# GpSimd builds the identity, whole f32 products replace split ones and filler at the turn to the experts, staged chunks reordered

## The edit

- `ident` is made on GpSimd (a memset of ones, then `affine_select`) ahead of its other constants, and is no longer loaded. The small loads `wgd`, `gains` and `cap` are issued later.
- `warm_up` and `keep_clock` are gone.
- The last LayerNorm's turned rows are copied whole to `x_last` by VectorE, and split from there. The router's logits, and the gates and ups of duo 0 and the gates of duo 1, are now plain f32 products of whole weights with `x_last`, one sequence at a time (`whole_half`): the first sequence's stand where `keep_clock` stood. Duo 0 is not split for gates and ups, duo 1 only for ups. The router isn't split.
- Duo 2's load has a slot of its own; 7 loads are issued ahead of the table instead of 9.
- `fold` chunks 0 to 3 are loaded ahead of the cross query weights, in other slots. Two halves of the low parts of `wo` go from VectorE to GpSimd. The chain that makes the mask has one operation less, and `pick_rows` and `low("wo", 2)` come behind it.

```diff
 CHUNKS = ([("wq", g) for g in range(4)] + [("wk", 0), ("wvT", 0), ("wv", 0)] + [("wo", g) for g in range(4)]
-          + [("cwk", 0), ("ctx", 0), ("cwk", 1), ("cwq", 0), ("cwq", 1), ("fold", 0), ("fold", 1), ("cwq", 2), ("cwq", 3)]
-          + [("fold", j) for j in range(2, 8)])
+          + [("cwk", 0), ("ctx", 0), ("cwk", 1), ("fold", 0), ("fold", 1), ("cwq", 0), ("cwq", 1), ("fold", 2), ("fold", 3), ("cwq", 2), ("cwq", 3)]
+          + [("fold", j) for j in range(4, 8)])
...
@@ -50,25 +50,26 @@
 SPLIT = {c: i for i, c in enumerate(SPLITS)}
 
 SLOT_OF_CHUNK = {("wq", 0): 0, ("wq", 1): 1, ("wq", 2): 2, ("wq", 3): 3, ("wk", 0): 4, ("wvT", 0): 5, ("wv", 0): 6, ("wo", 0): 7, ("wo", 1): 0,
-                 ("wo", 2): 1, ("wo", 3): 2, ("cwk", 0): 3, ("cwk", 1): 4, ("ctx", 0): 5, ("cwq", 0): 6, ("cwq", 1): 7, ("cwq", 2): 0, ("cwq", 3): 1,
-                 ("fold", 0): 2, ("fold", 1): 3, ("fold", 2): 2, ("fold", 3): 3, ("fold", 4): 2, ("fold", 5): 3, ("fold", 6): 2, ("fold", 7): 3}
-OVER_KEYS = [("cwk", 1), ("ctx", 0), ("cwq", 0), ("cwq", 1)]
+                 ("wo", 2): 1, ("wo", 3): 2, ("cwk", 0): 3, ("cwk", 1): 4, ("ctx", 0): 5, ("cwq", 0): 2, ("cwq", 1): 3, ("cwq", 2): 0, ("cwq", 3): 1,
+                 ("fold", 0): 6, ("fold", 1): 7, ("fold", 2): 6, ("fold", 3): 7, ("fold", 4): 6, ("fold", 5): 7, ("fold", 6): 6, ("fold", 7): 7}
+OVER_KEYS = [("cwk", 1), ("ctx", 0)]
...
-LOWS_DVE = [(("wq", 1), 0), (("wq", 2), 0), (("wq", 3), 0), (("wk", 0), 0), (("wk", 0), 1), (("wv", 0), 0), (("wo", 0), 0), (("wo", 0), 1), (("wo", 1), 0),
-            (("wo", 1), 1), (("wo", 2), 0), (("wo", 2), 1), (("wo", 3), 0), (("cwk", 0), 0), (("ctx", 0), 0), (("ctx", 0), 1)]
+LOWS_DVE = [(("wq", 1), 0), (("wq", 2), 0), (("wq", 3), 0), (("wk", 0), 0), (("wk", 0), 1), (("wv", 0), 0), (("wo", 0), 0), (("wo", 1), 0),
+            (("wo", 2), 0), (("wo", 2), 1), (("wo", 3), 0), (("cwk", 0), 0), (("ctx", 0), 0), (("ctx", 0), 1)]
 LOWS_POOL = [(c, i) for c in SPLITS for i in range(2) if (c, i) not in LOWS_DVE]
 LAST_LOW_DVE = {c: max([LOWS_DVE.index(x) + 1 for x in LOWS_DVE if x[0] == c], default=0) for c in SPLITS}
 LAST_LOW_POOL = {c: max([LOWS_POOL.index(x) + 1 for x in LOWS_POOL if x[0] == c], default=0) for c in SPLITS}
 GROUPS, WIDTH = 4, 32
+CHAIN = 7
...
-SLOT_OF = [0, 1, 0] + [SLOT_ORDER[d % RAW_SLOTS] for d in range(DUOS - 2)]
+SLOT_OF = [0, 1] + [SLOT_ORDER[d % RAW_SLOTS] for d in range(DUOS - 1)]
...
-LOADS_BEFORE_TABLE, LOADS_BEFORE_READS, LOADS_BEFORE_THIRD = 9, 10, 14
+LOADS_BEFORE_TABLE, LOADS_BEFORE_READS, LOADS_BEFORE_THIRD = 7, 8, 14
...
-    s["rT"] = moe.parts("rT", [P, KT, COLS])
+    s["x_last"] = moe.sb("x_last", [P, KT, TOK])
...
-            if name in ("rows2", "rows3"):
+            if name == "rows3":
+                return s["x_last"][:, :, i * P:(i + 1) * P]
+            if name == "rows2":
                 return ps[:, 0:D].rearrange("p (k n) -> p k n", k=KT)
...
                         before = max(k for k in range(d) if SLOT_OF[k] == SLOT_OF[d])
-                        sp.wait_ge(sem["gu_lo"], 2 * before + 2)
+                        if before == 0:
+                            sp.wait_ge(sem["ups_done"], 1)
+                        elif before == 1:
+                            sp.wait_ge(sem["gates_done"], 2)
+                        need(sp, sem["gu_lo"], 2 * before - 1)
                         sp.wait_ge(sem["dn_lo"], before + 1)
...
-                    if c == LASTING - 1:
+                    if chunk == ("wk", 0):
                         sp.dma_start(s["wgd"][:].rearrange("p k n -> p (k n)"), a["wgd"]).then_inc(sem["wgd_loaded"], 16)
+                    if chunk == ("wo", 1):
                         sp.dma_start(s["gains"][:], a["gains"]).then_inc(sem["gains_loaded"], 16)
...
+                def chain_over():
+                    pool.wait_ge(sem["chain"], CHAIN)
...
-                def router_low():
-                    pool.wait_ge(sem["router_hi"], 1)
-                    nc.gpsimd.tensor_tensor(s["rT"][1][:], s["router"][:], f32(s["rT"][0][:]), ALU.subtract).then_inc(sem["router_lo"], 1)
-
                 def gate_up_low(d):
-                    pool.wait_ge(sem["gu_hi"], d + 1)
+                    pool.wait_ge(sem["gu_hi"], d)
                     hi, lo = s["wgu"][d % GU_RING]
-                    for half_at in (0, HALF):
+                    for half_at in (0, HALF)[d == 1:]:
...
+                nc.gpsimd.memset(s["ident"][:], 1.0).then_inc(sem["ident_ones"], 1)
+                pool.wait_ge(sem["ident_ones"], 1)
+                nc.gpsimd.affine_select(s["ident"][:], s["ident"][:], [[-1, P]], ALU.is_equal, 0.0, base=0, channel_multiplier=1).then_inc(sem["ident_ready"], 1)
                 nc.gpsimd.memset(s["neghalf"][:], -0.5).then_inc(sem["consts_set"], 1)
                 nc.gpsimd.memset(s["wgd_wide"][:], 0.0).then_inc(sem["wide_zero"], 1)
                 pool.wait_ge(sem["consts_set"], 1)
-                norm(0), norm(1), low("wq", 1), low("wq", 2), widen_gates(), low("wq", 3), low("wv", 0), low("wo", 3), low("cwk", 0), normalise(0)
+                norm(0), norm(1), low("wq", 1), low("wq", 2), widen_gates(), low("wq", 3), low("wv", 0), low("wo", 0), low("wo", 1), low("wo", 3), chain_over(), low("cwk", 0), normalise(0)
...
+                    if name == "rows3":
+                        act.wait_ge(sem["x_last_ready"], i + 1)
...
-                    if name == "kT":
+                    if name == "kT" and v // 2 < len(OVER_KEYS):
                         split_low_ready(act, OVER_KEYS[v // 2])
...
-                    cols = slice(0, GATE_UP if d < DUOS else KT * P)
+                    cols = slice(HALF if d == 1 else 0, GATE_UP if d < DUOS else KT * P)
...
-                act.dma_start(s["ident"][:], a["ident"]).then_inc(sem["ident_loaded"], 16)
...
                 high(("wo", 2)), high(("wo", 3)), gate_exp(), job("k", 0), high(("cwk", 0)), high(("ctx", 0)), job("k", 1), high(("cwk", 1))
-                high(("cwq", 0)), job("v", 0), job("v", 1), exp(0), high(("cwq", 1)), job("fold", 0), exp(1), squares(0), job("fold", 1), p_hi(0)
+                job("v", 0), job("v", 1), exp(0), high(("cwq", 0)), high(("cwq", 1)), job("fold", 0), exp(1), squares(0), job("fold", 1), p_hi(0)
...
-                squares(12), turned(10), exp(11), o_hi(9), squares(13), turned(11), gate_up_high(0), gate_up_high(1), squares(14), turned(12)
-                p_hi(10), exp(12), p_hi(11), turned(13), router_high(), o_hi(10), squares(15), turned(14), p_hi(12), o_hi(11), exp(13), exp(14)
-                turned(15), p_hi(13), o_hi(12), p_hi(14), exp(15), o_hi(13), job("rows3", 0), p_hi(15), o_hi(14), p_hi(16), o_hi(15), route_exp(0)
-                o_hi(16), gate_up_high(2), down_high(1), weights_out(0), job("rows3", 1), route_exp(1), silu_table(), silu(0), gate_up_high(3)
...
-                    nc.vector.tensor_tensor(job_target((name, i), 1), job_source((name, i)), f32(job_target((name, i), 0)), ALU.subtract
+                    whole = job_bank((name, i))[:, 0:D].rearrange("p (k n) -> p k n", k=KT) if name == "rows3" else job_source((name, i))
+                    nc.vector.tensor_tensor(job_target((name, i), 1), whole, f32(job_target((name, i), 0)), ALU.subtract
                                             ).then_inc(sem["job_lo"], 1)
+
+                def last_rows(b):
+
+                    dve.wait_ge(sem["job_done"], JOB[("rows3", b)] + 1)
+                    if b == 0:
+                        dve.wait_ge(sem["item_done"], len(ITEMS))
+                    nc.vector.tensor_copy(s["x_last"][:, :, b * P:(b + 1) * P],
+                                          job_bank(("rows3", b))[:, 0:D].rearrange("p (k n) -> p k n", k=KT)).then_inc(sem["x_last_ready"], 1)
...
-                    nc.vector.tensor_scalar(s["keep"][:], s["bias"][:], TINY, -1.0, ALU.is_ge, ALU.add).then_inc(sem["chain"], 1)
+                    nc.vector.tensor_scalar(s["keep"][:], s["bias"][:], TINY, -MASKED, ALU.is_ge, ALU.mult).then_inc(sem["chain"], 1)
                     nc.vector.tensor_scalar(s["bias0"][:], s["bias"][:], 0.0, None, ALU.max).then_inc(sem["chain"], 1)
                     dve.wait_ge(sem["chain"], 6)
-                    nc.vector.tensor_scalar(s["keep_neg"][:], s["keep"][:], -MASKED, None, ALU.mult).then_inc(sem["chain"], 1)
-                    dve.wait_ge(sem["chain"], 7)
-                    nc.vector.tensor_tensor(s["madd"][:], s["bias0"][:], s["keep_neg"][:], ALU.add).then_inc(sem["chain"], 1)
+                    nc.vector.scalar_tensor_tensor(s["madd"][:], s["keep"][:], MASKED, s["bias0"][:], ALU.add, ALU.add).then_inc(sem["chain"], 1)
...
-                gather_rows(), low("wk", 0), take_delta_parts(), low("wv", 0), take_delta(), pick_rows(), low("wo", 0), low("wo", 1), take_parts(), low("wo", 2)
-                clamp_gates(), key_biases(), low("wo", 3), low("cwk", 0), low("ctx", 0), mask(0), row_max(0), job("v", 0), job("v", 1), mask(1)
```

(126 more changed lines are left out.)

5 lines of the change are left out of this document (removed).

## What the kernel has to compute

```python
x = x + attn(layernorm(x))     # bias = sigmoid(q_flat @ Wg) * (v_flat @ Wd); allowed = causal & (bias > 0); o @ Wo
x = x + xattn(layernorm(x), ctx)   # q, k = rmsnorm per head; softmax(q k) v @ Wo
h = layernorm(x)
x = x + ffn(h)

# ffn
shared = jnp.dot(silu(h @ shared_gate_w.T) * (h @ shared_up_w.T), shared_down_w.T)
shared = sigmoid(h @ shared_expert_gate_w.T) * shared
probs = softmax(h @ router_w.T)
top_vals, top_idx = lax.top_k(probs, 8)
top_vals = top_vals / jnp.sum(top_vals, axis=-1, keepdims=True)
comb = jnp.zeros((T, E)).at[jnp.arange(T)[:, None], top_idx].add(top_vals)
for e in range(64):
    g, u = jnp.split(h @ gate_up_proj[e].T, 2, axis=-1)
    acc += (silu(g) * u) @ down_proj[e].T * comb[:, e][:, None]
```

## Baseline

| what | value |
|---|---|
| time, median of 3 | 209.73 us (208.98 to 210.54) |
| profiled execution | 210.66 us |
| its span, slowest core; all cores | 208.9 us; 205.3 to 208.9 us |
| TensorE (PE) busy | 195.8 us, 94% |
| VectorE (DVE), ScalarE (ACT), GpSimd (POOL) busy | 153.9, 133.9, 105.8 us |
| granted TensorE clock, all 40 slices | 9 of 10 tenths or more |
| chain that ended last, by engine | PE 76%, DVE 14%, DMA 4%, ACT 3% |
| on it, by line | three lines of `matmul3` 19% each, `s_ident<-ident` 4% |

### Its profile

The page is one execution under the profiler, slowest core; times in us unless marked ns, Lnnn a source line. Parts: engine busy times, 40 slices in busy tenths (PEclk is TensorE's granted clock), DMA queues, the critical chain, the costliest instruction groups (busy, mean ns, idle before and its releaser), DMA issues.

```text
span 208.9 us, 4058 instructions; the slowest of 8 cores (205.3 to 208.9 us)
## 1 busy us (share of the span) xinstructions
PE 195.8 (94%) x1436; PEld 179.9 (86%) x1436; DVE 153.9 (74%) x295; ACT 133.9 (64%) x313; POOL 105.8 (51%) x98
## 2 busy tenths in 40 slices
PE   2499998899999899999999999899999999999994
PEld 1289877787999688788989999899999999999993
DVE  2322789999998875888887868567885688788761
ACT  2055868797878767679899673378656546664330
POOL 2136323187337457655748430955666376577300
PEclk9999999999999999999999999999999999999999
DMA  4999991864330000160001379734899998201001
GB/s 69 307 324 299 311 310 29 298 205 108 104 93 0 0 3 0 36 279 3 2 2 29 125 215 278 286 129 90 205 233 384 257 265 243 55 15 38 2 3 50
DMA packets 11221, 29.68 MB, mean 142 GB/s; under 512 B 1280, under 2 KB 5568, under 8 KB 11200
## 3 DMA queue, kind: packets, MB, share of 16 engines
q1 hardware_dynamic: 10912, 29.21, 46.8%
q10 hardware_dynamic: 288, 0.20, 0.3%
HBM read 29.08 MB, written 0.33 MB: 141 GB/s over the span
## 4 chain that ended last, share of the span: by engine, by line
PE 76%; DVE 14%; DMA 4%; ACT 3%; issue 1%; POOL 0%; ACTq 0%; DVEq 0%
PE bank L118 19%; PE bank L120 19%; PE bank L119 19%; PE bank L1077 4%; DMA s_ident<-ident 4%; PE bank L1161 3%; PE bank L989 3%; PE bank L1091 3%; DVE s_woL L697 2%; ACT s_probs L554 2%; DVE s_nmax L731 1%; PE bank L1051 1%; DVE s_sums L761 1%; PE bank L1288 1%; DVE s_item_var L763 1%
## 5 line engine op out<-in xcount | busy, mean ns | idle before, releaser
L462 POOL TENSOR_TENSOR s_probs<-s_probs,s_rinv 128x512 f32<-128x512 f32 (+1 forms) x17 | 16.8, 989 | 24.7 <-DVE s_rinv L735 24.7
L468 POOL TENSOR_TENSOR s_item_rstd<-s_item_var,s_neghalf 128x4 f32<-128x4 f32 x16 | 16.1, 1009 | 11.7 <-DVE s_item_var L763 11.4
L622 ACT ACTIVATE s_silu<-bank 128x512 f32<-128x512 f32 x16 | 9.4, 595 | 18.9 <-PE bank L120 18.9
L118 PE MATMUL bank<-s_wdnH,s_innerL 128*128 128x256 f32 x64 | 18.2, 285 | 0.0
L119 PE MATMUL bank<-s_wdnL,s_innerH 128*128 128x256 f32 x64 | 18.1, 283 | 0.0
L120 PE MATMUL bank<-s_wdnH,s_innerH 128*128 128x256 f32 x64 | 18.1, 283 | 0.0
L817 DVE TENSOR_TENSOR s_act<-bank,s_silu 128x512 f32<-128x512 f32 x16 | 11.0, 689 | 9.1 <-PE bank L120 9.1
L829 DVE TENSOR_TENSOR bank<-s_act,s_shares 128x512 f32<-128x512 f32 x13 | 16.6, 1280 | 0.0
L810 DVE TENSOR_TENSOR s_wdnL<-s_raw,s_wdnH 128x512 fp32r<-128x512 f32 x16 | 13.6, 852 | 1.1 <-ACT s_wdnH L600 1.1
L478 POOL TENSOR_TENSOR s_wgu3L<-s_raw,s_wgu3H 128x512 fp32r<-128x512 f32 x8 | 11.1, 1409 | 6.6 <-ACT s_wgu3H L593 6.6
L478 POOL TENSOR_TENSOR s_wgu1L<-s_raw,s_wgu1H 128x512 fp32r<-128x512 f32 x8 | 11.7, 1489 | 4.7 <-ACT s_wgu1H L593 4.7
(11 more groups left out here) (259 smaller groups left out, 767.8 us busy)
## 6 DMA issues: line engine op xcount, KB each, us to landing
s_raw<-experts SPq DMA_DIRECT2D x16, 768.0 KB, 8.8
s_stage<-attn SPq DMA_DIRECT2D x16, 512.0 KB, 7.7
s_stage<-fold SPq DMA_DIRECT2D x8, 384.0 KB, 3.4
s_shares<-weight_table SPq DMA_DIRECT2D x8, 384.0 KB, 9.4
s_stage<-attn SPq DMA_DIRECT2D x2, 256.0 KB, 7.4
s_stage<-ctx SPq DMA_DIRECT2D x1, 256.0 KB, 5.2
s_raw<-shared SPq DMA_DIRECT2D x1, 256.0 KB, 4.0
s_shares<-weight_table SPq DMA_DIRECT2D x2, 128.0 KB, 3.1
```

What stands on the lines that cost most here:

```text
L118: nc.tensor.matmul(out, ll, rh, start=start, stop=False, skip_group_check=True)
L462: nc.gpsimd.tensor_tensor(probs, probs, unit_slot("rinv", u)[:, heads_of(i)].unsqueeze(2).to_broadcast(list(probs.shape)), ALU.mult).then_ ...
L468: nc.gpsimd.tensor_tensor(item_slot("item_rstd", r), item_slot("item_var", r), s["neghalf"][:], ALU.pow).then_inc(sem["item_rstd_ready"], 1)
```

## Expected

TensorE, busy 94% of the span, was taken to bound the kernel. The sum was 209.7 - 1.8 (start) - 1.0 (turn) - 0.4 (staging and mask chain) = 206.5 us, with 204.6 to 208.9 holding it 8 times in 10.

## On the chip

Faster: a run takes 0.69% less time than it did.

The changed kernel took 208.25 us in the median of 8 runs (207.56 to 208.82), the kernel before 209.64 us in the median of 8. The ratio is 0.9931, with a 95% interval from 0.9908 to 0.9954: faster by 0.7%. The forecast was 206.5 us. The median before counts one run of 222.82 us, which the ratio leaves out; the other seven have 209.56 us as their median.

The account below looks back on a forecast made before the run.

Parts of the forecast that it names:

- the start: Start: transposes wait for the 0/1 matrix's load, rows ready at 6.75 us; GpSimd making it earlier saves 1.8 of 1.98 us.
- the turn: Turn to the experts: filler's start to gates of duo 2 goes from 10.44 us to 9.4, a gain of 1.0.
- the step on the staging: Around 32 to 72 us: fold order, halves moved to GpSimd, shorter mask chain touch waits under 1 us each; gain 0.4.
- the warm-up products: At the start: they stood in a wait and give nothing by themselves.
- The strongest rival of the prediction: Slower first products without warm-up, lead lost waiting for weights, late experts: about 3 us, 212.0; over 1% slower 0.07.
- late experts: Part of the slower case: the seven loads ahead of the table bring experts late; no size of its own.

## Afterwards

### Why the prediction was wrong

The prediction was 206.5 us, the time 208.25. It had three terms: the start 1.8 us, the turn 1.0, and the new order of staging with the shorter mask chain 0.4, all as gains. What made the kernel faster is the turn to the experts (TensorE's stretch there fell from 10.43 to 9.33 us) and the earlier start (0.91 us at the first split query product); the new order of staging took 0.93 us back.

The stretches below are cut from TensorE's timeline at instructions that both kernels have, and are medians over the cores with a granted clock of 1.00 in one execution of each kernel. The first split query product is TensorE's first product of a high and a low part; it follows the whole products of the start.

**The main cause of the shortfall: the step on the staging has the wrong sign.** It counted 0.4 us for waits of under 1 us that the new order would shorten. In fact TensorE's stream from the first fold to the last grew from 27.96 to 28.89 us. The cross query chunks now arrive behind the first folds, so ScalarE splits two of them (1.04 and 1.06 us, with 0.32 us for the second one's load between) right ahead of copying the first fold's result, where before it split one, and the second fold waits until that result has left its bank. With the second of these splits moved ahead of the fourth fold's copy and nothing else, the stretch took 27.94 to 27.97 us on all six cores at full granted clock, the kernel 207.48 us in its one execution with every core at full clock; with the old order of chunks put back, and ScalarE's with it, it took 27.97 (27.95 to 28.14 on eight cores), the kernel 207.60 (again one execution). So the loads' order itself costs nothing, and the 0.7 us of waiting for a fold's load that it took away bring nothing either: the third fold comes up to 0.8 us sooner without it (5.79 us behind the first fold, against 5.79 to 6.58 before), but the fifth comes 14.1 to 14.2 us behind the first either way.

**The mask chain and the halves given to GpSimd.** From the first split query product to the first fold TensorE took 23.78 us before and after. The chain does end 1.35 us sooner (counted from the first split query product, 16.01 against 17.36), but the first mask comes no sooner (20.40 against 20.41), because two pieces of VectorE's work now stand between: `pick_rows` and both low halves of the third `wo` chunk. TensorE does get to the first fold 1.0 us sooner (22.07 us against 23.06), and waits there for the values' low part, which VectorE ends at 23.72 us as before. This is VectorE in the kernel before, core 1:

```profile
30.75 0.17 DVE L894 TENSOR_TENSOR s_m_madd<-s_m_bias,s_m_keep_neg 128x8 f32<-128x8 f32 x1
30.84 0.69 DVE L697 TENSOR_TENSOR s_woL<-s_stage,s_woH 128x512 fp32r<-128x512 f32 x1
31.44 1.77 DVE L697 TENSOR_TENSOR s_cwkL<-s_stage,s_cwkH 128x512 fp32r<-128x512 f32 x1
```

and these are VectorE and GpSimd in the kernel after, core 3:

```profile
28.73 0.17 DVE L907 SCALAR_TENSOR_TENSOR s_m_madd<-s_m_keep,s_m_bias 128x8 f32<-128x8 f32 x1
28.82 0.22 DVE L821 TENSOR_TENSOR s_pick<-s_ident 128x64 fp32r<-128x64 f32 x1
28.95 2.98 DVE L703 TENSOR_TENSOR s_woL<-s_stage,s_woH 128x512 fp32r<-128x512 f32 x3
31.85 0.68 DVE L703 TENSOR_TENSOR s_cwkL<-s_stage,s_cwkH 128x512 fp32r<-128x512 f32 x1
```

```profile
29.15 1.62 POOL L463 TENSOR_TENSOR s_cwkL<-s_stage,s_cwkH 128x512 fp32r<-128x512 f32 x1 [1.45 <-ACT s_cwkH L531]
```

What was won ahead of the chain is paid behind it. That an idle gap of VectorE ahead of the chain was at fault was my first reading, and it is refuted: with the third chunk's low part put back into that gap the stretch took 23.97 us. With all of the old staging put back, and the start, the shorter chain and the turn as changed, it took 23.57, so the operation less in the chain is worth 0.21 us there.

**The start: right mechanism, too large a term.** The load of the 0/1 matrix did hold the first transposes, and TensorE no longer waits for it. The forecast counted 1.8 us of the 1.98 that it read from the slowest core of one profile. Three things made it less.

- The wait for that load differed from core to core (2.6 us on one, none on another), and in the median of the cores the transposes moved by 1.39 us (7.06 to 5.67).
- The transposes themselves take 0.20 us longer until the first whole product (1.92 against 1.72 us), since they now start before the second sequence's rows are ready. The one core of the kernel before that did not wait for the matrix took 1.93 us as well.
- The forecast said that the warm-up products "give nothing by themselves". Without them the first whole products took 5.60 us in the mean of 48 cores, with them 4.94 in the mean of 16. With the products put back into the changed kernel, the mean span of a core (its time from first to last instruction) went from 205.55 to 205.15 us, but on another chip than the kernel it is compared with, and the products' length scatters from core to core by more than the gain. So how much of the miss is theirs is not settled.

At the first split query product 0.91 us was left in the two profiles (13.88 to 12.97). With the start alone changed the cores' mean span was 206.08 us against 206.26 on the same chip, which is within the errors, and the one execution with every core at full clock took 208.83 us, 0.8 less than the 209.64 of the kernel before on another chip. My estimate from these is 0.8 to 0.9 us for the slowest core and less for the mean one.

The strongest rival of the prediction, a slower kernel, had three parts. That TensorE runs the first whole products longer did happen. That the early lead is then lost in waits for weights did not: with the start alone changed, every later stretch kept its length (23.77, 27.95 and 51.97 us against 23.78, 27.96 and 51.99). Nor do late experts show: from the table to TensorE's end it is 66.25 us against 66.24. The rival's 212.0 us does not follow from its 3 us either; from 209.7 that would be 212.7.

**The turn: right in mechanism and size, with misses inside that cancel.** Forecast was 10.44 us turning into 9.4; it became 9.34. The two groups of three half-blocks (four whole products each) took 2.68 and 2.65 us instead of 2.9: the 0.24 us for a product came from the busy time of the filler, while the next products started 2.29 us behind the filler (131.96 less 129.67), 0.23 for each product. The second sequence's transposes, wait and logits took 1.40 us instead of 1.7. The ups of duo 1 took 1.51 instead of 1.43, and turned weights, shares and table 1.10 instead of 0.5, of which 0.37 is a wait for the turned weights that was not foreseen. The prediction left out that the two stretches ahead of the turn also get shorter, by 0.13 and 0.15 us. Both belong to the turn's part of the change: they keep their length with the start alone changed and are as short with all of the old staging put back. In the second of them the first sequence's plain logits take 0.37 us where the split ones took 0.59; what shortens the first was not tested.

The sum now reads, from medians over the cores of one execution of each kernel: start -0.91, folds +0.93, ahead of the turn -0.28, turn -1.10, behind it +0.01, together -1.35; the times of the slowest core differ by -1.39 (209.64 to 208.25). The mean span of a core over all executions fell by less, 0.7 to 0.8 us (206.26 and 206.39 on two other chips, 205.55 after), so the start's 0.91 us may be high for a core that is not the slowest. The range of the prediction held the time, but its likeliest value lay 1.75 us below it: about 1.3 us from the sign of the staging term and 0.9 from the start, less some 0.4 that the turn and the stretches ahead of it gave beyond the forecast.

### What to carry to other kernels

When loads are reordered, follow the new order through every engine's list: a split that was harmless where its chunk used to arrive can stand ahead of a copy that TensorE needs. A wait read from the slowest core of one execution can be near the upper end of a spread (here 2.5 us of 0 to 2.6); look at all cores before counting it. And where an engine's stream has many fixed points, cut it there in both traces: the stretch that changed its length tells where to look.

### What the runs showed of the hardware

- VectorE's subtraction of one 128x512 tile from another took 0.68 to 0.69 us alone and 1.76 to 1.77 us where GpSimd had begun a subtraction of that size shortly ahead (before, core 1: VectorE at 31.44 for 1.77 us, GpSimd from 30.91 to 32.66). Where VectorE began first it kept its 0.69 us, and GpSimd's took 1.77 us (same core: VectorE at 10.95, GpSimd from 11.00 to 12.77) instead of the 1.3 us of others on that core. So work moved from VectorE to GpSimd can come back as VectorE's waiting when GpSimd starts first. The Trainium skill, "SBUF — State Buffer", section "SBUF: two separate sides", describes the port pair that the two share as "an exclusive lock, not a bandwidth split", which the instruction that starts first holds to its end. These rows agree: VectorE's longer one ends 0.55 us behind GpSimd's end, so at most 0.13 us of its usual 0.68 ran beside it.
- On core 5 of the kernel after, the 16 instructions of the first eight f32 products of whole weights start 0.43 us apart from the second to the thirteenth and 0.21 to 0.22 us apart over the last three, while the granted clock in the rows stood at 1.00 throughout (7.9 to 14 us). One is twice the other, as the levels of 1.2 and 2.4 GHz would make it; that it was the clock is a reading, since the granted clock in the rows does not change there. With products ahead of them whose result no one reads, the stretch of these products took 4.94 us in the mean of 16 cores, without 5.60 in the mean of 48; single cores scatter from 3.3 to 6.4 us.
- A memset and an `affine_select` of 128x128 on GpSimd took 0.20 and 0.29 us, and the matrix stood at 1.4 us; on the slowest core of the kernel before, the load of the same 64 KB needed 7.5 us from its issue.
